# Two attentions of a language tower: half copies of the causal sums, and another order of three small operations in the full attention

**Profile.** The page is one execution under the profiler, slowest core; times in us unless marked ns, Lnnn a source line. Parts: engine busy times, 40 slices in busy tenths (PEclk is TensorE's granted clock), DMA queues, the critical chain, the costliest instruction groups (busy, mean ns, idle before and its releaser), DMA issues.

```text
span 2831.0 us, 46256 instructions
## 1 busy us (share of the span) xinstructions
PE 2036.2 (72%) x11644; PEld 1258.3 (44%) x11683; DVE 1859.6 (66%) x3813; ACT 1179.6 (42%) x2256; POOL 1135.7 (40%) x1090
## 2 busy tenths in 40 slices
PE   2659958579877799999995539925599999246762
PEld 1447724357634434444442439922244444035551
DVE  2935562745464599999996714447688888668782
ACT  1324533235534246666664114412255555314551
POOL 5300020300021446666666472445355555537144
PEclk9879979889978689999997569958699999668995
DMA  3555420655411711111113223214322222512332
GB/s 81 201 158 117 90 66 12 248 126 118 99 34 58 257 29 51 41 46 46 41 45 118 100 87 92 85 30 156 108 63 57 56 62 55 130 41 91 103 113 71
DMA packets 225648, 253.56 MB, mean 90 GB/s; under 512 B 29851, under 2 KB 155836, under 8 KB 225019
## 3 DMA queue, kind: packets, MB, share of 16 engines
q1 hardware_dynamic: 216284, 232.95, 28.7%
q0 software_dynamic: 9216, 18.89, 2.5%
HBM read 128.58 MB, written 122.33 MB: 89 GB/s over the span
## 4 chain that ended last, share of the span: by engine, by line
PE 39%; DVE 17%; issue 13%; POOL 9%; DMA 8%; SPq 5%; ACT 4%; DVEq 2%; POOLq 1%; ACTq 1%; PEldq 0%
PE bank L1221 4%; PE bank L1142 4%; PE bank L1214 4%; PE bank L1178 4%; DMA work<-work 4%; SPq L968 3%; PE bank L1198 3%; PE bank L1978 3%; POOL rows_scr L1836 2%; DVE work L469 2%; PE bank L1576 2%; POOL work L661 2%; PE bank L1583 2%; DVE work L1384 2%; POOL work L1845 2%
## 5 line engine op out<-in xcount | busy, mean ns | idle before, releaser
L1283 ACT ACTIVATE work<-bank 128x1024 f32<-128x1024 f32 (+2 forms) x704 | 519.3, 742 | 518.7 <-PE bank L1178 246.5
L1384 DVE TENSOR_REDUCE work<-bank 128x1 f32<-128x512 f32 (+1 forms) x896 | 535.7, 629 | 93.5 <-PE bank L1142 60.5
L939 POOL TENSOR_TENSOR r_work<-work 128x1024 fp32r<-128x1024 f32 (+4 forms) x256 | 387.2, 1513 | 207.6 <-DVE r_work L939 107.2
L1142 PE MATMUL bank<-work 96*128 96x512 bf16 (+1 forms) x896 | 334.2, 377 | 48.6 <-DMA work<-v_scr 44.1
L939 DVE TENSOR_TENSOR r_work<-work 128x1024 fp32r<-128x1024 f32 (+3 forms) x256 | 285.9, 1117 | 20.6 <-ACT work L1283 19.2
L1178 PE MATMUL bank<-work 99*128 99x512 bf16 (+1 forms) x896 | 269.8, 363 | 20.9 <-DMA work<-work 20.3
L1214 PE MATMUL bank<-work 128*128 128x512 bf16 (+3 forms) x857 | 262.6, 371 | 28.7 <-ACT work L1296 22.7
L1381 DVE TENSOR_REDUCE work<-bank 96x4 f32<-96x512 f32 x192 | 131.7, 687 | 151.6 <-PE bank L1137 146.0
L1845 POOL DMA_INDIRECT work<-made_scr,work x128 | 128.0, 1000 | 225.0 <-DMA made_scr<-work 157.6
L1221 PE MATMUL bank<-r_work 128*128 128x512 f32 x512 | 212.1, 495 | 0.4 <-POOL r_work L939 0.4
L661 POOL TENSOR_TENSOR work<-work 128x352 bf16<-128x352 f32 (+2 forms) x80 | 90.6, 1133 | 266.3 <-DVE work L788 266.3
(11 more groups left out here) (265 smaller groups left out, 4336.6 us busy)
## 6 DMA issues: line engine op xcount, KB each, us to landing
z_scr<-work SPq DMA_DIRECT2D x256, 64.0 KB
work<-z_scr SPq DMA_DIRECT2D x64, 256.0 KB, 3.9
work<-k_stack SPq DMA_DIRECT2D x32, 444.0 KB
work<-q_stack SPq DMA_DIRECT2D x32, 432.0 KB
work<-rows_scr SPq DMA_DIRECT2D x108, 128.0 KB, 2.3
made_scr<-work SPq DMA_DIRECT2D x108, 128.0 KB
work<-q_stack SPq DMA_DIRECT2D x64, 192.0 KB
work<-k_stack SPq DMA_DIRECT2D x64, 192.0 KB
```

The source lines that it names most:

```text
L939: eng.tensor_tensor(R["rest"][t % 4][:, lo:T], R["p"][t % 4][:, lo:T], R["high"][t % 4][:, lo:T], ALU.subtract).then_inc(S[name], 1)
L1142: last = pe.matmul(o[:, 0:w], R["q"][0:sr, j, t * P:(t + 1) * P], R["k"][0:sr, j, k0:k0 + w], start=True, stop=True)
L1283: act.activation(o, x, ACT.Exp, scale=SCALE).then_inc(S["exp"], 1)
L1384: ins = v.tensor_reduce(R["mh"][:, j % 4, t, k0 // CH:k0 // CH + 1], o[:, 0:w], AX_X, ALU.max)
```

**Old kernel.**

| | before |
|---|---|
| median time | 2830.76 us |
| profiled execution, its own time | 2832.74 us |
| its span in the trace | 2831.0 us |
| TensorE busy in the span | 2036.2 us (72%) |
| VectorE busy in the span | 1859.6 us (66%) |
| ScalarE busy in the span | 1179.6 us (42%) |
| TensorE busy, full attention (1026 to 1522 us) | 453.26 of 496.00 us |
| VectorE busy, full attention | 450.86 us |
| TensorE busy, causal attention (2049 to 2426 us) | 348.94 of 377.00 us |
| VectorE busy, causal attention | 311.92 us |
| granted TensorE clock in both | 1.00 |

**Reference program.**

```
# full attention
scores = einsum('bhqc,bhkc->bhqk', q * scale, k)
z = einsum('bhqk,bhkc->bhqc', softmax(scores, axis=-1), v)
# causal attention, keys and values shared by two heads
att = einsum('bigph,bjgh->bgpij', q, k) / h ** 0.5
att = softmax(where(causal, att, -inf), axis=-1)
out = einsum('bgpij,bjgh->bgpih', att, v)
```

**Change tried.** In the causal attention the copy of the sums becomes two copies of one bank each: the first half in step 4, once step 3 is through, the second in step 7. The first value products of the next head wait for each half by itself. In the full attention VectorE makes the low part of step 2 ahead of the negation of the turned maxima, where it stood behind two maxima, and ScalarE makes the middle part in step 1 in place of step 2.

```
-        g["evacs"] = 3 if mode == "window" else 1
+        g["evacs"] = {"window": 3, "full": 1, "causal": 2}[mode]
...
-                elif t == 0:
+                elif t == 0 and g["packed"]:
                     pe.wait_ge(S["oev"], at(g["before"]["oev"] + (l * U + g["slots"] * i + j)))
...
                 for half, c0, c1 in halves:
+                    if t == 0 and g["mode"] == "causal":
+                        pe.wait_ge(S["oev"], at(g["before"]["oev"] + 2 * (l * U + g["slots"] * i + j) - 1 + half))
...
-                if t == 0 or g["mode"] != "window":
+                if t == 0 or g["mode"] == "full" or (g["mode"] == "causal" and t == 3):
...
-                    ins = act.activation(z.rearrange("p (s r) -> p s r", s=8),
-                                         bank[0:Z_ROWS, 6:8, :].rearrange("p a b -> p (a b)").rearrange(
-                                             "p (r s) -> p s r", s=8), ACT.Copy)
+                    half = t // 4
+                    ins = act.activation(z.rearrange("p (s h r) -> p h s r", s=8, h=2)[:, half, :, :],
+                                         bank[0:Z_ROWS, 6 + half, :].rearrange("p (r s) -> p s r", s=8), ACT.Copy)
...
                         sums(i, j, t)
+                    if g["mode"] == "causal" and t == 4:
+                        sums(i, j, 3)
                     if more and t == 0 and g["late"]:
                         split_high(i1, j1)
-                    if more and t == 2 and g["late"]:
+                    if more and t == 1 and g["late"]:
                         split_middle(i1, j1)
...
-                    if more and t == 0 and g["late"]:
+                    early = t == 0 and g["late"]
+                    if early:
+                        rest_of(*following(i, j, t, 2, g["steps"], g["slots"]))
+                    if more and early:
                         split(i + (j + 1) // g["slots"], (j + 1) % g["slots"])
                     for s in now:
                         maximum(i2, j2, s)
-                    if more or t + 2 < g["steps"]:
+                    if not early and (more or t + 2 < g["steps"]):
                         rest_of(*following(i, j, t, 2, g["steps"], g["slots"]))
```

**Predicted.** It took TensorE and VectorE as both full between two stalls per head in the full attention. Causal 14 us plus full 9 us (heads of 15.9 to 16.0 us, not 16.3) made 23 us: 2808 us, range 2795 to 2821.

**Outcome.** The edit hardly moved the run time (+0.4%).

The changed kernel takes 2842.64 us (median of five, 2842.49 to 2848.98) beside 2831.62 us of the kernel before (median of five): a ratio of 1.004, 95% interval 1.0022 to 1.0058. It is slower.

A forecast was written before the change was run, and what follows sets the result against it.

The forecast's parts named there:

- The causal attention: Causal attention, sums copied in two halves: TensorE starts sooner, about 0.45 us a head, 14 us over 31 passages.
- VectorE's idle 0.51 us: Causal attention: VectorE idles 0.51 us per head for TensorE, said to cap what is passed on.
- The rows' wait: Full attention: TensorE's 0.61 us wait for the split maxima's rows goes, as they come about 1 us sooner.
- The slip of TensorE's second maximum: Full attention, head's start: TensorE's next maximum needs the bank the negation frees, so slips some 0.6 us.
- the delay of the negation: Full attention: the low part, 1.21 us, starts in the 0.44 us gap and holds the negation back about 0.75 us.
- What I set against the slip: Full attention: VectorE gets back its idle 0.44 us before the negation, but then waits for TensorE's late maxima.
- the two other conditions that I had set: Slower case, about 2850 us, chance 0.04: the rows' wait only moves, and the maxima absorb the causal gain.

**Why the prediction was wrong.**

**The main cause.** In the full attention VectorE's low part, put ahead of the negation of the turned maxima, held back the bank of PSUM that TensorE's second maximum needs. TensorE waited 0.81 to 0.99 us per head for it, and in every third or fourth head it then ran at half speed for some 3 us. The changed kernel took 2842.64 us, 1.004 of the kernel before. With the old order put back alone it took 2791.65 us, 0.9845 of the kernel before; with the early low part kept but the maxima turned into another bank, it took 2794.14 us, 0.9851. The wait and the slow clock together cost 47.3 us in the full attention, more than the 40.0 us that the rest of the change gained.

**The causal attention was right, and under-sized.** I forecast 0.45 us a head, 14 us in all, with VectorE's idle 0.51 us as the cap. It gained 18.7 us over 31 passages from one head to the next, 0.60 us a head. The half copies took 0.58 us in place of one of 1.00 us. The first copy falls where ScalarE waits anyway, and the second lets TensorE start as soon as its other work is done. VectorE's idle time was no cap, since more than it was gained; nearer to the gain is TensorE's own wait, 0.82 us a head, less the 0.15 us that are left of it. No run parted the two.

**The rows' wait went, and was worth more than the 0.61 us I gave it.** The middle part one step earlier removed TensorE's wait for the rows of the split maxima (19.8 us in 30 heads before, 2.7 us in one head after). Alone in this stage it shortened the head (the mean distance from one negation to the next) from 16.21 to 15.43 us, 0.78 us. Why that is more than the wait, 0.66 us a head by the 19.8 us, was not tried.

**The slip of TensorE's second maximum was the step that failed, at two points.** I had seen that the low part holds the negation back and that TensorE's second maximum needs the bank, so the mechanism was right; I put the delay of the negation at 0.75 us and TensorE's slip at 0.6 us. Measured from the end of the reduction before the turn, the negation came after 1.74 us in place of 0.44 us, 1.3 us later. I had taken the low part at the 1.21 us that it took in its old place, where GpSimd stood idle when it started; in the new place GpSimd's low part of the step before is still running and it took 1.80 us. The kernel before shows the reduction ahead of the turn and what GpSimd started beside the low part:

```profile
1415.91 0.17 DVE L1391 TENSOR_REDUCE work<-work 128x8 f32<-128x16 f32 x1
...
1418.66 0.85 POOL L1053 TENSOR_TENSOR work<-work 8x128 f32<-8x128 f32 x1 [1.84 <-ACT work L1323]
```

Started after the negation instead, when GpSimd was all but done, the same instruction took 1.21 us. The Trainium skill, page "SBUF — State Buffer", section "Who interferes with whom", says that a VectorE instruction with two inputs in SBUF contends with a GpSimd instruction that reads SBUF; the traces agree, 1.80 us for the low part started beside GpSimd's and 1.21 us started as that ended. In the old place it was the GpSimd instruction, which started later, that took longer: 0.85 us, where it takes 0.42 us in the changed kernel, with no such neighbour.

**What I set against the slip was worth nothing.** I credited VectorE with the 0.44 us it stood idle before the negation, and let that offset part of the slip. With VectorE's old order put back it has this gap in every head, and the head takes 15.43 us; with the gap filled and the maxima turned into another bank the head takes 15.43 us too. So filling the gap gave nothing, and there was nothing to set against the slip of TensorE's second maximum. From 0.92 us after that reduction it went to 2.07 us, by 1.15 us, and this was passed on almost whole: 1.11 us a head, 32.2 us in the stage.

**The half clock was missing altogether.** In the changed kernel the granted clock was 0.91 in heads of 18.2 us and 1.00 in those of 16.5 us. In the slow stretch of such a head single products of 512 columns came 0.43 us apart in place of 0.22 us, the lower of the two levels (1.2 and 2.4 GHz). Just before, in one such head, TensorE had stood idle 0.68 us for the maxima and 0.99 us for the negation. With that second wait filled by useless products, and the values of step 0 no earlier, the clock stayed at 1.00, the heads at 16.5 us, and the kernel took 2828.9 us, 0.9976 of the kernel before. That puts the clock at 0.50 us a head, 15.1 us in the stage. The Trainium skill, page "TensorE: Matmul & The Clock Gate", section "A second HAM failure mode: psum-queue depth-cycling", tells of a kernel in which short idle times between groups of products make the clock go down and up; here the trace shows the clock going down and up once in three or four heads.

**The sum.** From the first to the last copy of the sums the full attention took 495.1 us before, 473.8 us with the old order put back, 506.0 us with the wait filled and 521.1 us changed: 21.3 us gained by the rows, 32.2 us lost by the bank and 15.1 us lost by the clock, 26.0 us lost in sum. With the causal 18.7 us gained and 2.5 us lost elsewhere that is the 9.8 us between the spans. The early low part has a share in those 2.5 us too: from the first negation to the first copy the stage took 32.7 us, where it took 29.9 us before and 28.2 us with the old order put back. I had named the wait for the bank, 0.6 us in each passage, as the way in which the kernel could end slower, at 4 in 100 and about 2850 us. It came that way, but the two other conditions that I had set, that the rows' wait only moves and that the causal gain is lost, did not hold; that 2850 us lies near the measured 2842.64 us is luck, for the wait cost nearly twice what I gave it and the clock came on top.

**What to carry to other kernels.**

An idle gap of one engine is worth filling only if what is put there does not stand ahead of something that the engine at the limit waits for; look for who needs the next instruction's output, its semaphore or its buffer, before moving anything in front of it. Take an instruction's duration from a place where the same neighbours run as in the new place. And when the engine at the limit is TensorE, price a new wait twice, once as a wait and once as the half clock that may follow it; giving the buffer that comes free late to a later product can take such a wait away without moving any work.

**What the runs showed of the hardware.**

- VectorE's subtraction of 128 by 1024 elements took 1.80 us when started 1.17 us into a GpSimd subtraction of 1.90 us, and 1.40 us after 0.42 us of an unexplained idle time in the next head (lines below); in both it ended 1.07 to 1.09 us after GpSimd's. It looks as if it could not go on until GpSimd was through. That it is a lock was argued from these ends, and no run took GpSimd's work away by itself.

```profile
1422.94 1.89 POOL L939 TENSOR_TENSOR r_work<-work 128x1024 fp32r<-128x1024 f32 x1 [1.35 <-DVE r_work L939]
...
1424.52 1.40 DVE L939 TENSOR_TENSOR r_work<-work 128x1024 fp32r<-128x1024 f32 x1 [0.42 <-issue]
```

- TensorE's clock fell in 9 of 29 heads of the changed kernel (granted 0.91 over one such head), though from 1030 to 1480 us, where they lie, none of its waits was longer than 0.99 us: those of a head were 0.66 to 0.69 us and 0.81 to 0.99 us, with 1 us of work between them. The length of the second wait does not pick the heads, for it was 0.81 to 0.99 us in the nine and 0.81 to 0.99 us in the others. What does was not tried.
